# Segment sums with direction and step on the partitions, and a softplus with the absolute value and first tap on ScalarE

## What was changed

The step sizes are projected a second time with the direction on the upper or lower half of the partitions (DTW), for each column. The log decays (AD) and DEC are made in that layout, and a segment sum becomes one product for each column with a 128 x 64 mask matrix, written to that column's 64 output partitions. VectorE's softplus becomes seven steps of eight instructions, on 32 elements a partition where it was 16; ScalarE takes the absolute value ahead of exponential and logarithm, and the first tap of the convolution behind them. The other taps, the decays and the gate products are put in another order.

```diff
+NDT = (GROUPS * 2 + NB) * NH
-SP_STEPS = 8
+SP_STEPS, SP_ACTS = 7, 3
...
-            return AD[:, g, :, :].unsqueeze(3).broadcast_to([P, WAYS, NH, L]), REACH.unsqueeze(2).broadcast_to([P, WAYS, NH, L])
+            return AD[:, of(g), :].unsqueeze(3).broadcast_to([P, GB, NH, L]), FAR.unsqueeze(1).unsqueeze(1).broadcast_to([P, GB, NH, L])
...
                 if step == 1:
                     dve.wait_ge(dt_filled, y + 1)
-                    done = V.tensor_tensor(v.rearrange("p (b h) -> p b h", h=NH), DT_PS[:, 0:GROUPS * WAYS * NH].rearrange("p (b h) -> p b h", h=NH),
-                                           small("dtb").unsqueeze(1).broadcast_to([P, GROUPS * WAYS, NH]), ALU.add)
-                elif step == 3:
-                    dve.wait_ge(sp_exp, y + 1)
+                    done = V.tensor_tensor(v.rearrange("p (b h) -> p b h", h=NH), DT_PS[:, 0:NDT].rearrange("p (b h) -> p b h", h=NH),
+                                           small("dtb").unsqueeze(1).broadcast_to([P, NDT // NH, NH]), ALU.add)
+                elif step == 2:
+                    dve.wait_ge(sp_act, SP_ACTS * y + 2)
                     done = V.tensor_scalar(diff, e, 1.0, 1.0, ALU.add, ALU.subtract)
                 else:
                     dve.wait_ge(sp_step, SP_STEPS * y + step - 1)
-                    if step == 2:
-                        V.tensor_scalar(m, v, 0.0, None, ALU.max)
-                        done = V.scalar_tensor_tensor(na, v, -1.0, v, ALU.mult, ALU.min)
+                    if step == 3:
+                        V.scalar_tensor_tensor(den, diff, 0.0, diff, ALU.is_equal, ALU.add)
+                        dve.wait_ge(sp_act, SP_ACTS * y + 3)
+                        done = V.scalar_tensor_tensor(ln, diff, 0.0, ln, ALU.is_equal, ALU.max)
                     elif step == 4:
-                        V.scalar_tensor_tensor(kept, diff, 0.0, e, ALU.is_equal, ALU.mult)
-                        done = V.scalar_tensor_tensor(den, diff, 0.0, diff, ALU.is_equal, ALU.add)
+                        done = V.reciprocal(r, den)
                     elif step == 5:
-                        done = V.reciprocal(r, den)
+                        done = V.tensor_tensor(r, r, e, ALU.mult)
                     elif step == 6:
-                        V.tensor_tensor(kept, kept, m, ALU.add)
-                        done = V.tensor_tensor(r, r, e, ALU.mult)
-                    elif step == 7:
-                        dve.wait_ge(sp_ln, y + 1)
                         done = V.tensor_tensor(f, ln, r, ALU.mult)
                     else:
-                        done = V.tensor_tensor(DT[:, :, :, :].rearrange("p g w h -> p (g w h)"), f, kept, ALU.add)
+                        done = V.scalar_tensor_tensor(DTS[:, :], v, 0.0, f, ALU.max, ALU.add)
...
                 for step in range(1, SP_STEPS + 1):
                     softplus(y, step)
-                    if 1 < step < SP_STEPS:
-                        tap(y, step - 2)
+                    if step in (4, 6):
+                        tap(y, step // 2 - 1)
                 log_decays(y)
-                tap(y, TAPS - 1)
-                for g in range(GROUPS):
-                    decays(y, g)
+                for k in range(3, TAPS):
+                    tap(y, k)
+                    if k == 4:
+                        decays(y, 0)
+                decays(y, 1)
...
-                act.wait_ge(sp_step, SP_STEPS * y + 2)
-                A.activation(SP[:, 8, :], SP[:, 2, :], ACT.Exp).then_inc(sp_exp, 1)
-                act.wait_ge(sp_exp, y + 1)
-                A.activation(SP[:, 7, :], SP[:, 8, :], ACT.Ln, bias=1.0).then_inc(sp_ln, 1)
+                act.wait_ge(sp_step, SP_STEPS * y + 1)
+                A.activation(SP[:, 7, :], SP[:, 0, :], ACT.Abs).then_inc(sp_act, 1)
+                act.wait_ge(sp_act, SP_ACTS * y + 1)
+                A.activation(SP[:, 1, :], SP[:, 7, :], ACT.Exp, scale=-1.0).then_inc(sp_act, 1)
+                act.wait_ge(sp_act, SP_ACTS * y + 2)
+                A.activation(SP[:, 2, :], SP[:, 1, :], ACT.Ln, bias=1.0).then_inc(sp_act, 1)
+                act.wait_ge(x0_filled, y + 1)
+                A.activation(CONV[:, :], X0_PS[:, 0:TOK], ACT.Identity, bias=small("cbias", 0), scale=small("conv0", TAPS - 1)).then_inc(conv_step, 1)
...
+                for b in range(NB):
+                    for way in range(WAYS):
+                        at = GROUPS * WAYS * NH + b * NH
+                        last = mm(DT_PS[way * L:(way + 1) * L, at:at + NH], U[:, y, b, :], INW[:, 2 * DIN + NBC + way * NH:2 * DIN + NBC + (way + 1) * NH], start=True, stop=True)
...
                     if g == 1:
+                        gates(y, 0)
                         turn_c(y)
-                        gates(y)
+                        gates(y, 1)
                         products(y)
...
-                for way in range(WAYS):
-                    last = mm(SEG_PS[g][:, 0:NH * L], SEGM[way], DEC[:, g, way, :, :].rearrange("p h l -> p (h l)"), start=way == 0, stop=way == WAYS - 1)
+                for b in range(GB):
+                    last = mm(SEG_PS[g][b * L:(b + 1) * L, 0:NH * L], SEGM, DEC[:, g, b, :, :].rearrange("p h l -> p (h l)"), start=True, stop=True)
```

More of the change, by code:

```diff
@@ L71 @@
 WAYS = 2
-CONST = {"ident": P, "segf": P, "segb": P, "reach": WAYS * L, "own": L, "tri": NE * NE}
+CONST = {"ident": P, "seg": L, "reach": WAYS * L, "far": L, "own": L, "tri": NE * NE}
 SMALL = {"conv0": TAPS, "cbias": FT + 1, "drow": NH, "fcd": FT * NH, "normw": FT, "bdown": 1, "dtb": NH, "alog": NH, "gate": 1}
@@ L112, in small @@
             return EARLY[:, lo:hi] if k is None else EARLY[:, lo + k:lo + k + 1]
-        IDENT, SEGM, OWN = const("ident"), [const("segf"), const("segb")], const("own")
+        IDENT, SEGM, FAR, OWN = const("ident"), const("seg"), const("far"), const("own")
         REACH, TRI = const("reach").rearrange("p (w l) -> p w l", l=L), const("tri").rearrange("p (a b) -> p a b", b=NE)
@@ L155, in program @@
         BC, CP = sb("BC", [P, L]), sb("CP", [P, L + 2])
-        SP = sb("SP", [P, 10, GROUPS * WAYS * NH])
-        DT, AD = sb("DT", [P, GROUPS, WAYS, NH]), sb("AD", [P, GROUPS, WAYS, NH])
+        SP = sb("SP", [P, 8, NDT])
+        DTS, AD = sb("DTS", [P, NDT]), sb("AD", [P, NB, NH])
+        DT = DTS[:, 0:GROUPS * WAYS * NH].rearrange("p (g w h) -> p g w h", w=WAYS, h=NH)
+        DTW = DTS[:, GROUPS * WAYS * NH:].rearrange("p (b h) -> p b h", h=NH)
         GD = sb("GD", [P, GROUPS, NH])
@@ L172, in carve @@
             return out
-        CONV, XS, SZ, DEC, GH, RS = carve((PAIRS - 4) % SLOTS, [(TOK,), (FT, TOK), (FT, TOK), (GROUPS, WAYS, NH, L), (GROUPS, WAYS, NH, L), (GROUPS, GT)])
+        CONV, XS, SZ, DEC, GH, RS = carve((PAIRS - 4) % SLOTS, [(TOK,), (FT, TOK), (FT, TOK), (GROUPS, GB, NH, L), (GROUPS, WAYS, NH, L), (GROUPS, GT)])
         W, DG, GM, XT, YZ, SQ = carve((PAIRS - 3) % SLOTS, [
@@ L252, in program @@
         dt_filled, x0_filled, bc_filled, z_filled = sem("dt_filled"), sem("x0_filled"), sem("bc_filled"), sem("z_filled")
-        sp_step, sp_exp, sp_ln, ad_made, dec_made = sem("sp_step"), sem("sp_exp"), sem("sp_ln"), sem("ad_made"), sems("dec_made")
+        sp_step, sp_act, ad_made, dec_made = sem("sp_step"), sem("sp_act"), sem("ad_made"), sems("dec_made")
         conv_step, bc_made, x1_made, xs_made, z_made = sem("conv_step"), sem("bc_made"), sem("x1_made"), sem("xs_made"), sem("z_made")
@@ L624, in softplus @@
             def softplus(y, step):
-                v, m, na, diff, den, r, kept, ln, e, f = (SP[:, n, :] for n in range(10))
+                v, e, ln, diff, den, r, f = (SP[:, n, :] for n in range(7))
                 if step == 1:
                     dve.wait_ge(dt_filled, y + 1)
-                    done = V.tensor_tensor(v.rearrange("p (b h) -> p b h", h=NH), DT_PS[:, 0:GROUPS * WAYS * NH].rearrange("p (b h) -> p b h", h=NH),
-                                           small("dtb").unsqueeze(1).broadcast_to([P, GROUPS * WAYS, NH]), ALU.add)
-                elif step == 3:
-                    dve.wait_ge(sp_exp, y + 1)
+                    done = V.tensor_tensor(v.rearrange("p (b h) -> p b h", h=NH), DT_PS[:, 0:NDT].rearrange("p (b h) -> p b h", h=NH),
+                                           small("dtb").unsqueeze(1).broadcast_to([P, NDT // NH, NH]), ALU.add)
+                elif step == 2:
+                    dve.wait_ge(sp_act, SP_ACTS * y + 2)
                     done = V.tensor_scalar(diff, e, 1.0, 1.0, ALU.add, ALU.subtract)
@@ L655, in log_decays @@
                 dve.wait_ge(sp_step, SP_STEPS * (y + 1))
-                V.tensor_tensor(AD[:, :, :, :].rearrange("p g w h -> p (g w) h"), DT[:, :, :, :].rearrange("p g w h -> p (g w) h"),
-                                ANEG[:, :].unsqueeze(1).broadcast_to([P, GROUPS * WAYS, NH]), ALU.mult).then_inc(ad_made, 1)
+                V.tensor_tensor(AD[:, :, :], DTW, ANEG[:, :].unsqueeze(1).broadcast_to([P, NB, NH]), ALU.mult).then_inc(ad_made, 1)
             def decays(y, g):
```

(21 more changed lines are left out.)

## What the kernel has to compute

```python
def _hydra(u, in_w, conv_w, conv_b, dt_bias, A_log, D, fcD_w, norm_w, out_w):
    zxbcdt = u @ in_w.T
    ...
    dt_fw = jax.nn.softplus(dt2[..., :NH] + dt_bias)
    dt_bw = jax.nn.softplus(jnp.flip(dt2[..., NH:], 1) + dt_bias)
    xBC = jax.nn.silu(_causal_conv(xBC, conv_w, conv_b))
    ...
    A = -jnp.exp(A_log)
    y_fw = _ssm_scan(x4, dt_fw, A, Bm, Cm)
    y_bw = flip(_ssm_scan(flip(x4), dt_bw, A, flip(Bm), flip(Cm)))
    ...
h = _hydra(h, *hp)
h = _hydra(h, *hp)
```

## Where the time went without the edit

| what | value |
|---|---|
| median of 3 runs | 277.9 us (276.68 to 278.2) |
| time of the profiled execution: span of its slowest core | 274.1 us |
| spans of the 8 cores | 271.7 to 274.1 us |
| PE busy | 238.9 us (87%) |
| DVE busy | 105.0 us (38%) |
| ACT busy | 80.6 us (29%) |
| chain of waits: DMA of the context | 60% |
| chain of waits: PE | 36% |

### One profiled run, no edit

One profiled execution on the slowest core, in us unless ns is written; L12 is line 12 of the kernel. 1 busy time (PEld: TensorE's weight loads), 2 busy tenths in 40 slices (PEclk: granted clock), 3 DMA queues, 4 the chain that ended last, 5 costly groups with the idle time before them and its releaser, 6 DMA issues.

```text
span 274.1 us, 5455 instructions; the slowest of 8 cores (271.7 to 274.1 us)
## 1 busy us (share of the span) xinstructions
PE 238.9 (87%) x2202; PEld 158.2 (58%) x2202; DVE 105.0 (38%) x321; ACT 80.6 (29%) x220; POOL 31.1 (11%) x101
## 2 busy tenths in 40 slices
PE   0589959999889779788979997999999899999983
PEld 0477536555545456555556654666655589889740
DVE  0704111142233214111423443142241257979862
ACT  1113111112113132111112122122322145876561
POOL 8200000000000000000000001310000077000000
PEclk9999997999999999999999999999999999999999
DMA  7999999999999999999999999999999970000004
GB/s 228 300 330 320 340 323 347 328 328 330 336 341 341 337 328 352 337 342 337 347 335 347 335 337 335 348 335 349 337 331 313 308 270 10 2 2 1 2 4 153
DMA packets 8521, 75.54 MB, mean 276 GB/s; under 512 B 1072, under 2 KB 1328, under 8 KB 3504
## 3 DMA queue, kind: packets, MB, share of 16 engines
q1 hardware_dynamic: 8496, 75.19, 81.6%
HBM read 74.14 MB, written 1.05 MB: 274 GB/s over the span
## 4 chain that ended last, share of the span: by engine, by line
DMA 60%; PE 36%; SPq 1%; issue 1%; DVE 1%; ACT 0%
DMA K<-ctx 60%; PE CT_PS L1071 12%; PE S_PS L1296 3%; PE S_PS L1096 2%; PE CTX_PS L1135 2%; PE GEN_PS L1157 1%; PE CT_PS L1157 1%; SPq L323 1%; PE C_PS L1101 1%; PE CTX_PS L1143 1%; PE S_PS L1151 1%; PE CTX_PS L1349 1%; PE CT_PS L1360 1%; PE GEN_PS L1304 1%; PE GEN_PS L1369 1%
## 5 line engine op out<-in xcount | busy, mean ns | idle before, releaser
L1071 PE MATMUL CT_PS<-K,KEYW 128*64 128x256 f32 x1024 | 125.1, 387 | 18.6 <-DMA K<-ctx 18.2
L1071 PEld LDWEIGHTS CT_PS<-K,KEYW 128*64 128x64 f32 x1024 | 71.9, 138 | 53.2 <-issue 18.8
L490 DVE TENSOR_REDUCE NEGMAX<-S_PS 128x1 f32<-128x257 f32 x32 | 13.5, 420 | 98.2 <-PE S_PS L1096 98.2
L880 ACT ACTIVATE PR<-S_PS,NEGMAX 128x257 f32<-128x257 f32 x32 | 15.3, 477 | 104.3 <-DVE NEGMAX L490 104.3
L411 POOL COPY PL<-PR 128x1 f32<-128x1 f32 x32 | 5.9, 184 | 184.5 <-DVE PR L500 184.5
L873 ACT COPY CT<-CT_PS 128x256 f32<-128x256 f32 x32 | 12.0, 374 | 47.8 <-PE CT_PS L1071 47.8
L1096 PE MATMUL S_PS<-CT,QB 128*128 128x257 f32 x64 | 21.7, 421 | 0.1
L1096 PEld LDWEIGHTS S_PS<-CT,QB 128*128 128x128 f32 x64 | 9.6, 190 | 9.9 <-issue 9.6
L1135 PE MATMUL CTX_PS<-PT,C 128*64 128x64 f32 x256 | 14.5, 234 | 0.0
L1109 PE MATMUL PT_PS<-CONSTS,PR 128*128 128x128 f32 x64 | 14.0, 300 | 0.0
L506 DVE TENSOR_TENSOR PD<-PT_PS,CONSTS 32x512 f32<-32x512 f32 x7 | 4.8, 679 | 24.0 <-PE PT_PS L1116 24.0
(11 more groups left out here) (268 smaller groups left out, 271.3 us busy)
## 6 DMA issues: line engine op xcount, KB each, us to landing
K<-ctx SPq DMA_DIRECT2D x25, 2048.0 KB, 26.0
K<-ctx SPq DMA_DIRECT2D x12, 1024.0 KB, 24.0
K<-ctx SPq DMA_DIRECT2D x4, 512.0 KB, 25.1
X<-x SPq DMA_DIRECT2D x1, 1024.0 KB, 5.5
QUERYW<-queryw SPq DMA_DIRECT2D x1, 1024.0 KB, 9.1
out<-XN SPq DMA_DIRECT2D x4, 256.0 KB, 2.6
WA<-wa SPq DMA_DIRECT2D x1, 784.0 KB, 27.1
TAPB<-taps SPq DMA_DIRECT2D x1, 560.0 KB, 21.8
```

What stands on the lines that cost most here:

```text
L490: V.reduce_max(NEGMAX[:, i % 2:i % 2 + 1], S_PS[i % 2][:, 0:NKV], AX.X, negate=True).then_inc(max_made, 1)
L880: A.activation(PR[:, i % 2, :], S_PS[i % 2][:, 0:NKV], ACT.Exp, bias=NEGMAX[:, one], scale=1.0, accum_out=SUMS[:, one]).then_inc(exp_made, 1)
L1071: last = mm(CT_PS[i % 2][c * LKV:(c + 1) * LKV, 0:KMAIN], WKV[:, e, :], K[:, i % SLOTS, e, c, :], start=e == 0, stop=e == EC - 1)
```

## On the chip

Slower: a run takes 0.71% more time than it did.

The kernel became slower: 279.67 us against 277.47 us (medians of 22 runs each), ratio 1.0071 with a 95% interval of 1.0049 to 1.0092, so 1.4 to 2.6 us, 2.0 us in the middle. Some runs of either kernel are slow ones, in which the cores of a die show a lower granted clock and take a few per cent longer; the medians contain them and the ratios do not, so the medians stand 2.2 us apart.

What follows compares the result with a forecast made beforehand. Three engines were taken as full together, TensorE named by the chain of waits. VectorE's +0.1 us plus the projection's delay made about +0.6 us a layer, cut to +0.45, +0.9 in all: 278.8 us, range 277.0 to 280.2.

Steps and rivals of the forecast that it cites:

- The added products: Head of each layer: 16 short instructions added to the step-size projection cost 0.5 to 0.75 us, delaying softplus and everything behind.
- The shorter segment sums: Near each layer's end: each group's sum takes 0.43 us instead of 0.86, saving 1.7 us of TensorE time in all.
- ScalarE's gain of about 0.1 us from earlier sums: Last exponential of a layer: with the sums ready sooner, ScalarE could gain about 0.1 us.
- VectorE's net of +0.1 us a layer: Step-size sum onward: some 0.7 us of work shed against 0.8 us of new waits, before the projection's delay.
- Its first tap: Convolution tap taken off VectorE: 0.54 us long, about 0.4 us of it not overlapped and so saved.
- Less some slack: Whole layer: about +0.6 us cut to +0.45 us for slack, +0.9 us over both layers.
- ScalarE's 1,024-element activation in the first layer: First layer: this activation also waits for the later taps; no size of its own given.
- The way to the other side: Added products cost only 0.2 us; early sums and lighter VectorE pull each layer's tail in by 0.5 us: 276.9 us.

## Afterwards

### Why the prediction was right in direction and low in size

The prediction said 278.8 us, 0.9 us more than the 277.9 of before, and gave 277.0 to 280.2 us as its range. The kernel takes 279.67 us and the ratio puts the loss at 2.0 us (1.4 to 2.6). The direction and the largest term held, two sizes did not, and the small gain that was expected from the sums did not come from them. The time itself came nearer than the difference: 277.9 was the median of three runs and 277.47 that of 22, which hides 0.4 us. Of the outcomes, within 0.5% had the largest chance, 0.45, and did not come; the ratio lies at slower by over 0.5%, which had 0.37.

The main cause is the second projection of the step sizes: eight short products, 16 instructions, stand ahead of the softplus in each layer, and VectorE's chain starts 0.57 us later. Measured from the first step-size product of the first layer to the first mix behind the second, the two layers took 28.2 us before the change and 29.95 after; without the added products they took 29.12. Those 0.83 us are nearly half of the 1.73. The second layer gave back the whole 0.57 us, the first only 0.26, because there the softplus then waits for ScalarE's table load instead. Behind the next product, where the softplus does not wait for them, the added products cost 0.24 us instead of 0.83, and only in the second layer. The other 0.90 us, which stay without the products, belong to the new softplus and the waits that it brings (0.33 in the second layer, 0.57 in the first with its wait for the table load).

- **The added products, put at 0.5 to 0.75 us a layer: right.** The step-size sum starts 1.20 us behind the first product instead of 0.62.
- **The shorter segment sums, said to save TensorE time (an estimated 0.43 us for 0.86, 1.7 us in all) of which little reaches the end: right in effect, the saving too large.** One sum steps on after 0.58 us, 0.28 less, and for the first sum of a layer the 132-column products around it take the difference back: up to the start of the second sum TensorE needs 1.80 us with short sums and 1.79 with long ones. So about 0.28 us a layer were saved there, not 0.86. With each sum as long as before, everything else as changed, the layers took the same 29.95 us. In the first layer TensorE waits instead, 0.22 us for ScalarE and 0.26 us for VectorE, where with the long sums it waits once for 0.18.
- **ScalarE's gain of about 0.1 us from earlier sums: wrong.** The last part of a layer, from the first skip factors to the output, became 0.05 and 0.02 us shorter, but it is just as short with the sums as long as before, so the earlier sums did not do it; what did was not isolated. From the table load to the last exponential ScalarE takes 2.17 us in the first layer where it was 2.25, and 2.48 in the second, with short sums as with long ones; in the second a copy waits for VectorE.
- **VectorE's net of +0.1 us a layer: wrong, and the first failed step.** From the step-size sum to the first skip factors it lost 0.30 and 0.35 us. The prediction set 0.7 us of shed work against 0.8 us of waiting. The runs divide the loss in the second layer: the kernel before with the new softplus and order of taps alone, on 16 elements, lost 0.23 us there, and the changed kernel without the added products, on 32 elements, 0.33; the difference of about 0.1 us lies between the sum and the log decays (2.68 and 2.79 us), so the doubled elements cost that much. For the longer old softplus the doubling cost 0.21 us. The prediction had no term for it. Its first tap, put at about 0.4 us, was worth 0.32: with the tap back on VectorE the layers took 30.59 us, 0.64 more, so handing it over is not at fault. How the rest divides between the 0.56 us of idle time for absolute value and exponential and the dependent short steps, which stand 0.2 us apart with no tap between them, was not measured.
- **"Less some slack", 0.6 us a layer cut to 0.45: wrong, the second failed step.** Nothing was left over in slack. The delay of the products and the loss on VectorE make 0.57 + 0.30 and 0.57 + 0.35 us, and the layers grew by 0.83 and 0.90 us. The 1.73 us together are within the interval of the timed difference; with 0.57 + 0.1 us and no slack the prediction would have said 1.3 us.
- **ScalarE's 1,024-element activation in the first layer, said to wait for the later taps: it does, and costs no more than before.** It starts at 240.53, behind the SiLU of the taps, and the next SiLU follows at 241.66 instead of at its source's 241.2; the profile's chain of waits goes through both. But VectorE's idle time behind the exponential, which stood at 0.22 us before, is 0.19, and the first layer grew less than the second. With the new layout but the old softplus and order of taps VectorE does not wait there, and the last part of the first layer takes 5.95 us instead of 6.03, so at most 0.08 us lie here; that was not isolated.
- **The way to the other side**, products at 0.2 us and a tail earlier by 0.5 us, did not come: 0.57 us, and 0.05 us at most.

The Trainium skill, "VectorE: DVE Perf Modes", section "The TRN2 errata — SBUF-src ops pay a fixed extra latency per instruction", says that a VectorE instruction with a source in SBUF pays a fixed cost, so that small operands take long for their size. The traces agree for the short steps: 0.17 us with 16 elements a partition, 0.18 to 0.19 with 32. The reciprocal grew by more, from 0.25 us to 0.35.

### What to carry to other kernels

Where a change adds work at the head of a chain and saves work near its end, price both by what waits for them: here taking away 0.57 us ahead of the softplus gave back all of it in the second layer and 0.26 us in the first, where a table load then stood in its place, and the 0.29 us by which each sum became shorter gave nothing. Removing an instruction that fills a wait gains less than its duration, since part of the wait is left behind: the first tap takes 0.46 us, and handing it over saved 0.32. A shorter instruction can also slow its neighbours, so measure from the one ahead of it to the one behind. When the times scatter by a per cent, measure from an instruction that opens the changed stretch to one that closes it: over eight cores that agreed within 0.05 us.

### What the runs showed of the hardware that was not expected

- Two products with 64-column weights into different output halves, 256 columns each in f32, took 0.58 us, the pair of 128-column ones 0.87: two thirds, not half. The 132-column products behind them, between the two sums, stepped on after 0.65 us instead of 0.45 (242.31 to 242.96; with the long sums 239.98 to 240.43), and those ahead of the first sum after 0.57 instead of 0.47, so that the first short sum saved nothing. Why was not isolated.
- The reciprocal grew from 0.25 us to 0.35 from 16 to 32 elements a partition, where the other short steps grew by 0.01 to 0.02.
- A table load of ScalarE took 1.28 us, and the absolute value behind it started 0.01 us after its end. The Trainium skill, "ScalarE: Activation LUTs", section "What ACT_TABLE_LOAD costs", gives about 1283 ns for the load and about 1380 ns of drain. The load agrees; no drain lies behind it here, where 229.38, 1.28 and 230.67 follow one another, and the measurement decides.
